# Macaron block on one core: three rounds of key tiles for causal attention, GpSimd's additions as steps, finer steps in a new order

## The chip, the core and the metric

The kernel runs on one core of a Trainium2 chip. Its engines work beside one another, each through its own queue in order: TensorE (PE in the rows; PEld is its weight load), VectorE (DVE), ScalarE (ACT), GpSimd (POOL) and SyncE (SP), which issues the transfers. They meet only at semaphores. The metric is the time of one execution on the device in us; smaller is better.

## The reference

Sixteen sequences of 512 tokens and 256 features in float32 go through six sub-layers with residuals. The reference, cut:

```python
x = x + 0.5 * L0_ffn(layernorm(x))     # A: 3 cycles of a small coupling network, exact gelu
x = x + L0_attn(layernorm(x))          # B: causal attention, 16 heads, rope, latent keys and values
x = x + 0.5 * L0_ffn(layernorm(x))     # C: as A
x = x + 0.5 * L1_ffn(layernorm(x))     # D: s = x @ Win; relu(s * W1 + b1), sum with W2; @ Wout
x = x + L1_attn(layernorm(x))          # E: attention with strided keys, then up, relu, down (E2), norm (E3)
x = x + 0.5 * L1_ffn(layernorm(x))     # F: as D

# in B
scores = jnp.einsum('bhqd,bhkd->bhqk', q, k) * scale
scores = jnp.where(causal[None, None], scores, -jnp.inf)
out = jnp.einsum('bhqk,bhkd->bhqd', jax.nn.softmax(scores, axis=-1), v)

# in D and F
h = relu(s[..., None] * W1 + b1)       # 64 features x 16 inner
g = jnp.einsum('btmh,mh->btm', h, W2) + b2
out = jnp.einsum('btm,md->btd', g, Wout) + bout
```

## The kernel before

The unit of work is one sequence `q` (512 tokens, four tiles of 128). A sub-layer is a chain of **steps** named by letters: `stats`, `normal` and `xt` normalize and transpose; `h1`, `h2`, `h3`, `tf`, `back` are the layers of A and C; `latent`, `kvt`, `turn`, `content`, `max`, `shift`, `exp`, `sum`, `divide`, `att`, `proj` are attention; `up`, `down`, `centre`, `scale` follow E; `inner` and `mout` are D and F.

The order is written by hand in the table `TURN`. `1:exp.B.3.0` is the step `exp` of B, heads' group 3, round 0, for the sequence one ahead of the turn's own. `all_steps` (L64) unrolls the table for all turns; so three or four sequences are under way at once, at different sub-layers. Every engine walks the same list and issues its part of each step; a step's parts on different engines are linked by semaphores. A step that stands earlier in the list stands earlier in every engine's queue that has a part in it.

PSUM has 8 banks. Scores and maxima take pairs of banks, in turns (0, 1) and (2, 3); the sums of a group accumulate in bank 4; all else takes 5, 6, 7 in turn. `content.B` puts the keys' contents into a pair of banks too. A step whose bank is not read out yet waits in `take`, and all of TensorE's queue with it.

Causal attention (B), for each of four groups of four heads: `max` finds each query's maximum, `shift` puts it into the queries, and then the keys are walked in tiles of 128, `kt` = 0 to 3. In `exp.B.g.kt` TensorE multiplies the key tile with the queries from `kt * 128` on (512, 384, 256, 128 columns), for two pairs of heads; ScalarE takes the exponentials into one of two buffers `PR`; GpSimd sets the triangle above the diagonal to zero (`causal`, L1271). `sum.B.g.kt` multiplies `PR` with the values and a column of ones (`VB`) and accumulates.

In D and F `inner` multiplies with `Win`; ScalarE computes eight Relus of 128x512 in a row from that bank (L1169), two inner features of each in a partition, and VectorE sums them with weights into `G` (L918), one behind the other; `mout` multiplies `G`.

GpSimd adds the biases of later steps to `X` and `XN` in place in its part of `xt` (`transposed`, L1229), 128x1024 in one instruction: one for D and F, two for E, two for E2. It also computes the powers for the norms (L1217), the rotated queries and keys (L1254) and the rounded copies `HI` from which the maxima are computed.

L465 is TensorE's helper `mm`, L476 its transposition. L1146 is the exponential, L1172 the Relu, L1104 and L1108 the copies of `content.B`, L1094 the copy of the latent, L855 its scaling, L927 the products into `G`, L815 `normalize`, L949 the first part of `down_added`, L1217 the power, L1233 GpSimd's addition for D and F.

Of the kernel before, what the change touches and what calls it, by code (L numbers as in the profile page):

```python
# [30 lines left out]
-1:exp.E.2.0 1:h3.A.1 0:proj.B 0:stats.C 1:tf.A.1 -1:max.E.1.1 0:normal.C -1:content.E.0 1:h1.A.2 -1:shift.E.1  # L31
-1:max.E.0.0 1:h2.A.2 0:xt.C 1:h3.A.2 -1:sum.E.3.0 -1:max.E.0.1 1:tf.A.2 0:h1.C.0 -1:max.E.0.2 -1:divide.E.3
1:back.A 1:stats.B -1:exp.E.1.0 0:h2.C.0 -1:max.E.0.3 -1:sum.E.2.0 0:h3.C.0 1:normal.B -1:exp.E.1.1 -1:shift.E.0
0:tf.C.0 -1:sum.E.1.0 1:xt.B -1:exp.E.0.0 -1:divide.E.2 -1:sum.E.1.1 1:latent.B -1:exp.E.0.1 1:turn.B.0.k
-1:sum.E.0.0 -1:exp.E.0.2 -1:sum.E.0.1 1:kvt.B 1:turn.B.0.q 1:content.B.0 -1:exp.E.0.3 -1:divide.E.1 0:h1.C.1
1:max.B.0.0 -1:sum.E.0.2 0:h2.C.1 1:max.B.0.1 -1:sum.E.0.3 0:h3.C.1 -1:divide.E.0 1:max.B.0.2 1:turn.B.1.k -1:att.E
1:v.B 1:shift.B.0 0:tf.C.1 1:exp.B.0.0 -1:proj.E 1:turn.B.1.q 1:exp.B.0.1 0:h1.C.2 -1:stats.E2 1:content.B.1
0:h2.C.2 -1:normal.E2 1:max.B.1.0 0:h3.C.2 -1:xt.E2 1:sum.B.0.0 0:tf.C.2 1:exp.B.0.2 -1:up.0 -1:up.1 1:sum.B.0.1
1:max.B.1.1 -1:up.2 0:back.C 1:max.B.1.2 0:stats.D 1:sum.B.0.2 -1:up.3 -1:up.4 1:exp.B.0.3 1:shift.B.1 1:turn.B.2.k
1:exp.B.1.0 1:sum.B.0.3 1:turn.B.2.q 0:normal.D 1:content.B.2 -1:up.5 1:exp.B.1.1 -1:up.6 1:max.B.2.0 0:xt.D -1:up.7  # L40
# [1 line left out]
-1:scale 1:sum.B.1.1 1:exp.B.1.3 -1:stats.F 0:mout.D 1:sum.B.1.2 1:exp.B.2.0 -1:normal.F 1:turn.B.3.k 1:sum.B.1.3
0:stats.E 1:exp.B.2.1 1:sum.B.2.0 -1:xt.F 1:turn.B.3.q 0:normal.E 1:exp.B.2.2 -1:inner.F 1:content.B.3 1:sum.B.2.1
1:exp.B.2.3 1:sum.B.2.2 1:max.B.3.0 -1:mout.F 1:max.B.3.1 0:xt.E 1:divide.B.1 1:sum.B.2.3 1:max.B.3.2 0:content.E.3
1:shift.B.3 2:stats.A 2:normal.A 0:v.E 1:exp.B.3.0 0:content.E.2 1:exp.B.3.1 1:sum.B.3.0 2:xt.A 1:exp.B.3.2 2:h1.A.0
# [1338 lines left out]
```

## Time and profile before

| | us |
|---|---|
| median of 3 runs | 3766.49 |
| lowest and highest | 3765.93, 3772.34 |
| the profiled execution | 3778.47 |
| its span, first to last instruction | 3776.5 |

| engine | busy us | share |
|---|---|---|
| TensorE | 3513.1 | 93% |
| VectorE | 2296.3 | 61% |
| ScalarE | 1934.1 | 51% |
| GpSimd | 957.0 | 25% |

A row of the timeline gives start, length, engine, line, operation, out<-in with shapes, count, and in brackets the time for which the engine had nothing to do before it and who ended that. Rows that follow one another closely are merged. Matmuls overlap, so a busy TensorE is not one at its peak. `PEclk` is the granted share of TensorE's full clock: 1.00 is 2.4 GHz, 0.50 is 1.2 GHz.

### The profile page before, as it was taken

What the parts mean: (1) busy time and instruction counts of PE and PEld (TensorE: products, weight loads), DVE (VectorE), ACT (ScalarE), POOL (GpSimd) and SP (SyncE); (2) the same over time, 40 slices, a digit from 0 to 9 for tenths busy, and PEclk for the clock granted to TensorE, in tenths of its full rate; (3) what the DMA queues carried; (4) which work ended last, traced back from release to release, by engine and by line L of the source; (5) the groups of instructions that cost most, each with busy time, mean ns of one, the idle gap of its engine ahead of it and who ended that gap; (6) DMA issues with size and microseconds to landing.
All of it is one profiled execution on the core that took longest, in us unless ns stands there. A gap on an engine that the chain in (4) does not pass through costs nothing.

```text
span 3776.5 us, 63466 instructions
## 1 busy us (share of the span) xinstructions
PE 3513.1 (93%) x24928; PEld 1994.7 (53%) x24928; DVE 2296.3 (61%) x4778; ACT 1934.1 (51%) x3075; POOL 957.0 (25%) x1037
## 2 busy tenths in 40 slices
PE   5778999999999999999999999999999999999966
PEld 3344555555555555555555555555555565555443
DVE  3446565666756666675666667566666756566442
ACT  2244645546464554646455464645546465554522
POOL 2213132231313223131322313123231313323111
PEclk8798999999999999999999999999999999999977
DMA  3000000000000000000000000000000000000000
GB/s 90 1 1 1 1 1 12 1 12 1 10 3 1 12 1 12 1 7 7 1 12 1 12 1 1 12 1 12 1 12 1 1 12 1 12 1 7 1 6 6
DMA packets 40884, 27.74 MB, mean 7 GB/s; under 512 B 19601, under 2 KB 39697, under 8 KB 40593
## 3 DMA queue, kind: packets, MB, share of 16 engines
q1 hardware_dynamic: 40592, 23.69, 2.2%
q8 instruction: 203, 3.33, 0.4%
q14 instruction: 89, 0.72, 0.1%
HBM read 15.30 MB, written 8.39 MB: 6 GB/s over the span
## 4 chain that ended last, share of the span: by engine, by line
PE 75%; DVE 19%; ACT 3%; issue 2%; POOL 1%; DVEq 0%; ACTq 0%; POOLq 0%
PE ps L465 67%; PE ps L476 7%; DVE G L927 3%; DVE XN L815 2%; DVE stats L806 2%; DVE MX L889 1%; DVE XN L868 1%; DVE MX L883 1%; DVE XN L865 1%; DVE X L969 1%; DVE XN L866 1%; DVE LT L855 1%; DVE mv L796 1%; DVE XN L960 1%; ACT L1146 1%
## 5 line engine op out<-in xcount | busy, mean ns | idle before, releaser
L1146 ACT ACTIVATE PR<-ps 128x1024 f32<-128x1024 f32 (+4 forms) x720 | 540.3, 795 | 604.9 <-PE ps L465 603.4
L465 PE MATMUL ps<-MAT 32*128 32x512 f32 (+5 forms) x4928 | 602.2, 520 | 68.0 <-ACT MAT L1108 52.1
L889 DVE TENSOR_REDUCE MX<-ps 128x2 f32<-128x1024 f32 (+3 forms) x512 | 392.2, 819 | 216.4 <-PE ps L465 214.2
L1217 POOL TENSOR_TENSOR rstd<-var,neg_half 128x4 f32<-128x4 f32 x144 | 150.1, 1042 | 1465.1 <-DVE var L798 1288.9
L465 PEld LDWEIGHTS ps<-MAT 32*128 32x128 f32 (+2 forms) x4928 | 275.7, 203 | 367.0 <-issue 237.5
L883 DVE TENSOR_REDUCE MX<-ps 128x2 f32<-128x1024 f32 (+6 forms) x256 | 219.7, 900 | 299.5 <-PE ps L465 299.5
L465 PE MATMUL ps<-XT,cn_w 128*128 128x256 f32 x1536 | 363.8, 390 | 11.5 <-DVE XT L826 10.8
L465 PE MATMUL ps<-other,cn_w 128*128 128x512 f32 (+2 forms) x1152 | 319.1, 481 | 14.9 <-ACT other L1066 7.6
L465 PEld LDWEIGHTS ps<-XT,cn_w 128*128 128x128 f32 x1536 | 289.7, 194 | 80.3 <-issue 22.4
L1275 POOL TENSOR_SCALAR_AFFINE_SELECT PR<-PR 128x512 f32<-128x512 f32 x256 | 178.9, 699 | 455.5 <-ACT PR L1146 455.1
L1254 POOL TENSOR_TENSOR MAT<-XN 128x512 f32<-128x512 f32 x128 | 163.7, 1279 | 478.4 <-DVE XN L868 478.4
L465 PE MATMUL ps<-HI 32*128 32x256 f32 (+4 forms) x3072 | 218.7, 374 | 45.1 <-DVE MX L889 23.8
L465 PE MATMUL ps<-XT,w_up 128*128 128x512 f32 x512 | 243.3, 610 | 1.0 <-ACT XT L1046 0.9
L815 DVE TENSOR_SCALAR XN<-X,mv,rstd 128x256 f32<-128x256 f32 x384 | 220.3, 635 | 25.3 <-POOL rstd L1217 23.9
L465 PE MATMUL ps<-w_down,other 128*128 128x256 f32 x1024 | 227.4, 380 | 0.0
L824 DVE TENSOR_TENSOR other<-other,XT 128x256 f32<-128x256 f32 x192 | 118.4, 617 | 171.8 <-ACT other L1089 171.8
L465 PEld LDWEIGHTS ps<-HI 32*128 32x128 f32 x3072 | 120.7, 197 | 179.7 <-issue 131.2
L465 PEld LDWEIGHTS ps<-w_down,other 128*128 128x128 f32 x1024 | 193.4, 190 | 33.8 <-issue 7.7
L1268 POOL CAST HI<-MAT 128x512 fp32r<-128x512 f32 (+3 forms) x256 | 156.3, 623 | 198.3 <-ACT MAT L1114 152.0
L1172 ACT ACTIVATE other<-ps,cols 128x512 f32<-128x512 f32 x256 | 174.9, 788 | 58.2 <-PE ps L465 58.2
L465 PE MATMUL ps<-XT,w_qk 128*128 128x512 f32 (+3 forms) x512 | 198.4, 535 | 0.8 <-ACT XT L1049 0.8
L465 PE MATMUL ps<-PR,VB 128*17 128x512 f32 (+3 forms) x2048 | 193.6, 457 | 1.5 <-POOL PR L1275 1.4
...
## 6 DMA issues: line engine op xcount, KB each, us to landing
...
```

The lines of the kernel that those rows point to most:

```text
L465: return pe.matmul(dst, lhsT, rhs, start=start, stop=stop, skip_group_check=True)
L476: last = pe.transpose(dst[:, t * P:(t + 1) * P], src(t), ident[:])
L815: last = dve.tensor_scalar(XN[:, c, t, :], src[:, t, :], mv[:, c, t, 0:1], rstd[:, c, t:t + 1], ALU.subtract, ALU.mult)
L824: dve.tensor_tensor(WT[:, a, tok], TF[:, a, tok], XT[:, c, 1, tok], ALU.mult)
L883: last = dve.tensor_reduce(MX[:, t0:t0 + len(parts), at], src[:, :, 0:len(parts) * nk].rearrange("p j (t k) -> p t j k", k=nk), AX_X, ALU.max)
L889: last = dve.tensor_reduce(MX[:, t, at], src[:, :, a:a + nk[pair]], AX_X, ALU.max)
L1146: freed(act.activation(PR[0:m, tile_of((s, q, g, kt)), 2 * pair:2 * pair + 2, q0:T], ps[0:m, b:b + 2, 0:T - q0], ACT.Exp, scale=SCALE[s]), ...
L1172: last = act.activation(U[:, area_of[s], j, :], src, ACT.Relu, scale=c_mw1[:, j:j + 1], bias=c_mb1[:, j:j + 1])
L1217: pool.tensor_tensor(rstd[:, c, :], var[:, c, :], neg_half[:], ALU.pow).then_inc(rstd_ready.sem, 1)
L1254: pool.tensor_tensor(dst, a, b, ALU.add).then_inc(rope_sum.sem, 1)
L1268: pool.tensor_copy(HI[:, content_tile((s, q, g), w, hi=True), 0:n], MAT[:, content_tile((s, q, g), w), 0:n]).then_inc(hi_ready.sem, 1)
L1275: pool.affine_select(out=p, in_=p, compare_op=ALU.is_ge, fill=0.0, base=0, pattern=[[0, 4], [1, P]], channel_multiplier=-1).then_inc(maske ...
```

## The change

Five things are changed together.

- **Rounds.** `exp_rounds` replaces the loop over `kt` in B: round 0 is key tile 0, round 1 tile 1, and round 2 holds tiles 3 and 2 side by side, 128 and 256 columns in one pair of banks. ScalarE takes its exponentials in one call for each pair of heads (2x384), GpSimd both triangles in one instruction, and `sum` goes through both tiles. The steps `exp.B.g.3` and `sum.B.g.3` are gone.
- **Relus.** `inner` keeps the multiplication; the eight Relus and the products on VectorE become four steps `relu.s.0` to `relu.s.3` of two each.
- **Coupling.** VectorE's part of `tf` becomes two steps `mix.s.k.0` and `mix.s.k.1`, one for each half of the tokens. `v.E` on TensorE becomes `part.E.0`, `part.E.1` and the rest.
- **Additions.** GpSimd's additions leave `xt` and become steps `bias.s.0` and `bias.s.1`, each for half the tokens (128x512). VectorE waits for the second half, or in `down` for its own.
- **Order.** `TURN` is written anew.

```diff
+def exp_rounds(s, g, T):
+    if s == "B":
+        return [(0, [(0, 0, 0)]), (P, [(1, P, 0)]), (P, [(3, 3 * P, 0), (2, 2 * P, P)])]
+    return [(0, [(t, 0, 0)]) for t in range(max(attention_shapes(s, T)[1][4 * g:4 * g + 4]))]
...
-1:divide.B.0 1:max.B.2.1 0:inner.D -1:down.0 1:max.B.2.2 -1:down.1 -1:centre 1:sum.B.1.0 1:exp.B.1.2 1:shift.B.2
+0:normal.D 1:max.B.2.0 0:xt.D -1:up.6 1:max.B.2.1 0:inner.D -1:up.7 0:relu.D.0 -1:down.0 1:max.B.2.2 0:relu.D.1
...
                     for pair in (0, 1):
...
                         dst = take(bank, "exp", s, q, g, r, pair, width=2)
-                        for a, b in parts:
-                            for n in range(2):
...
-                                last = mm(dst[0:m, n, 0:T - q0], columns, MAT[row, a, q0:T],
-                                          (a, b) == parts[0], (a, b) == parts[-1])
+                        for kt, q0, at in exp_rounds(s, g, T)[r][1]:
+                            for a, b in parts:
+                                for n in range(2):
...
+                                    last = mm(dst[0:m, n, at:at + T - q0], columns, MAT[row, a, q0:T],
+                                              (a, b) == parts[0], (a, b) == parts[-1])
...
-                        freed(act.activation(PR[0:m, tile_of((s, q, g, kt)), 2 * pair:2 * pair + 2, q0:T],
-                                             ps[0:m, b:b + 2, 0:T - q0], ACT.Exp, scale=SCALE[s]),
+                        freed(act.activation(PR[0:m, tile_of((s, q, g, r)), 2 * pair:2 * pair + 2, lo:T],
+                                             ps[0:m, b:b + 2, 0:T - lo], ACT.Exp, scale=SCALE[s]),
...
-                def inner(s, q):
+                def inner(s, q, i):
                     src = when_full(act, "s", s, q)
-                    for j in range(8):
+                    for j in (2 * i, 2 * i + 1):
...
-                def transposed(s, q):
-                    c = q % CH
+                def bias(s, q, n):
+                    x, xn = (t[:, q % CH, 2 * n:2 * n + 2, :] for t in (X, XN))
                     if s in "DF":
                         pool.wait_ge(xn_ready.sem, xn_ready.at(s, q))
-                        pool.tensor_tensor(X[:, c], X[:, c], bcast(bout_d), ALU.add).then_inc(biased.sem, 1)
+                        pool.tensor_tensor(x, x, bcast(bout_d), ALU.add).then_inc(biased.sem, 1)
+                        return
...
-                    p = PR[:, tile_of(("B", q, g, kt)), :, kt * P:(kt + 1) * P]
+                    lo, parts = exp_rounds("B", g, T)[r]
+                    n = len(parts)
+                    p = PR[:, tile_of(("B", q, g, r)), :, lo:lo + n * P].rearrange("p j (b k) -> p j b k", b=n)
```

ScalarE, in the middle of a turn, around the eight Relus of F (L1172 before, L1200 after). The exponentials are L1146 and L1174, `content.B.3` is L1104 and L1108, then L1131 and L1135. Before:

```order
L1146 ACTIVATE PR<-ps 128x2x384 x2
L1049 ACTIVATE XT<-ps 128x512 x2
L1146 ACTIVATE PR<-ps 128x2x256 x2
L1172 ACTIVATE other<-ps,cols 128x512 x8
L1104 ACTIVATE MAT<-ps 128x512
L1108 ACTIVATE MAT<-ps,cols 128x512
L1146 ACTIVATE PR<-ps 128x2x128 x2
```

After:

```order
L1174 ACTIVATE PR<-ps 128x1024 x2
L1200 ACTIVATE other<-ps,cols 128x512 x2
L1174 ACTIVATE PR<-ps 128x2x384 x2
L1200 ACTIVATE other<-ps,cols 128x512 x2
L1131 ACTIVATE MAT<-ps 128x512
L1135 ACTIVATE MAT<-ps,cols 128x512
L1200 ACTIVATE other<-ps,cols 128x512 x2
L1174 ACTIVATE PR<-ps 128x2x384 x2
L1200 ACTIVATE other<-ps,cols 128x512 x2
```

The row of eight is four pairs, with exponentials or the two copies of `content.B.3` behind each.

TensorE at the latent keys (`w_kv`) and their transposition (`ident,LT`, the step `kvt.B`). Before:

```order
L465 MATMUL ps<-w_kv,XT 128x64 x8
L465 MATMUL ps<-XT,w_q 128x512 x2
L465 MATMUL ps<-MAT 128x512 x4
L465 MATMUL ps<-XT,w_krope 128x512 x2
L465 MATMUL ps<-PR,VE 17x512 x4
L465 MATMUL ps<-MAT 128x512 x2
L465 MATMUL ps<-PR,VE 17x512 x4
L557 MATMUL ps<-ident,LT 128x128 x2
```

After:

```order
L478 MATMUL ps<-w_kv,XT 128x64 x8
L478 MATMUL ps<-XT,w_q 128x512 x2
L478 MATMUL ps<-MAT 128x512 x4
L478 MATMUL ps<-PR,VE 17x512 x4
L570 MATMUL ps<-ident,LT 128x128 x2
L478 MATMUL ps<-XT,w_krope 128x512 x2
```

The rotated keys (`w_krope`), an exponential's scores and a sum are no longer between them.

GpSimd from the last step of `D`'s norm to the rotation for the fourth group: powers (L1217, L1246), triangles (L1275, L1304), additions (L1233, L1262). Before:

```order
L1233 TENSOR_TENSOR X<-X,rows 128x1024
L1217 TENSOR_TENSOR rstd<-var,neg_half 128x4
L1275 AFFINE_SELECT PR<-PR 128x4x128 x2
L1217 TENSOR_TENSOR rstd<-var,neg_half 128x4
L1275 AFFINE_SELECT PR<-PR 128x4x128
L1254 TENSOR_TENSOR MAT<-XN 128x512
```

After:

```order
L1262 TENSOR_TENSOR X<-X,rows 128x512
L1246 TENSOR_TENSOR rstd<-var,neg_half 128x4
L1304 AFFINE_SELECT PR<-PR 128x4x128
L1304 AFFINE_SELECT PR<-PR 128x4x256
L1246 TENSOR_TENSOR rstd<-var,neg_half 128x4
L1262 TENSOR_TENSOR X<-X,rows 128x512
L1281 TENSOR_TENSOR MAT<-XN 128x512
```

The second half of the addition for D stands behind the power of F's norm (the second L1246), and a double triangle ahead of it.

## Rows read from the trace of the kernel before

**Rows 1.** The page, part 1: busy us, share and instructions of each engine.

```profile
PE 3513.1 (93%) x24928; PEld 1994.7 (53%) x24928; DVE 2296.3 (61%) x4778; ACT 1934.1 (51%) x3075; POOL 957.0 (25%) x1037
```

**Rows 2.** Windows: length, busy us of PE, PEld, DVE, ACT, POOL; clock, DMA, GB/s.

```profile
546.00:3426.00 2880.00, 2800.06 (x20280) 1592.88 (x20282) 1869.54 (x3866) 1583.67 (x2512) 769.99 (x819) 0.97 0.02 6
```

**Rows 3.** TensorE's waits in 546 to 3426: us, times, longest.

```profile
PE ps L465 <- ACT MAT L1108: 48.3, 13, 3.7
PE ps L465 <- DVE G L927: 11.0, 13, 1.5
PE ps L557 <- DVE LT L855: 8.0, 13, 0.6
```

**Rows 4.** Timeline of TensorE in one turn, at full clock and behind the wait.

```profile
1444.49 0.66 PE L476 MATMUL ps<-ident,MX 128*128 128x128 f32 x4
1445.07 0.84 PE L465 MATMUL ps<-PR,VB 128*17 128x384 f32 x8
1445.84 0.74 PE L465 MATMUL ps<-MAT 32*128 32x128 f32 x16
1446.51 1.99 PE L465 MATMUL ps<-m_out,G 128*128 128x256 f32 x8
...
1454.71 1.05 PE L465 MATMUL ps<-PR,VB 128*17 128x512 f32 x8
1455.69 1.09 PE L476 MATMUL ps<-ident,XN 128*128 128x128 f32 x8
...
1457.58 1.16 PE L465 MATMUL ps<-MAT 32*128 32x256 f32 x16
...
1467.27 1.22 PE L465 MATMUL ps<-MAT 32*128 32x128 f32 x8 [3.72 <-ACT MAT L1108]
...
1471.61 3.78 PE L465 MATMUL ps<-m_out,G 128*128 128x256 f32 x8 [0.71 <-DVE G L927]
```

**Rows 5.** Timeline of ScalarE in the same turn.

```profile
1454.80 1.51 ACT L1146 ACTIVATE PR<-ps 128x768 f32<-128x768 f32 x2 [0.87 <-PE ps L465]
...
1460.69 5.47 ACT L1172 ACTIVATE other<-ps,cols 128x512 f32<-128x512 f32 x8 [0.85 <-PE ps L465]
...
1466.01 0.64 ACT L1104 ACTIVATE MAT<-ps 128x512 f32<-128x512 f32 x1
...
1466.48 0.74 ACT L1108 ACTIVATE MAT<-ps,cols 128x512 f32<-128x512 f32 x1
```

**Rows 6.** Windows of 4 us in that turn; the clock is third from the end.

```profile
1464.00:1468.00 4.00, 0.73 (x6) 0.73 (x8) 3.86 (x7) 3.50 (x7) 1.91 (x4) 0.76 0.00 0
1468.00:1472.00 4.00, 3.29 (x39) 1.39 (x36) 3.86 (x5) 0.38 (x1) 1.57 (x2) 0.50 0.00 0
...
1488.00:1492.00 4.00, 4.00 (x22) 1.90 (x15) 0.00 (x0) 1.41 (x3) 0.00 (x0) 0.75 0.00 0
```

**Rows 7.** Timeline of all engines around the latent.

```profile
1565.09 1.94 PE L465 MATMUL ps<-XT,w_q 128*128 128x512 f32 x4
1565.29 0.38 ACT L1094 ACTIVATE LT<-ps 128x256 f32<-128x256 f32 x1 [0.97 <-PE ps L465]
...
1566.94 1.01 POOL L1217 TENSOR_TENSOR rstd<-var,neg_half 128x4 f32<-128x4 f32 x1 [11.25 <-DVE var L847]
1566.96 1.26 PE L465 MATMUL ps<-MAT 32*128 32x512 f32 x8
...
1572.07 1.77 DVE L855 TENSOR_SCALAR LT<-LT,rstd 128x64 f32<-128x64 f32 x4
```

**Rows 8.** Timeline: GpSimd's addition and the normalization beside it.

```profile
1459.66 2.35 POOL L1233 TENSOR_TENSOR X<-X,rows 128x1024 f32<-128x1024 f32 x1
1459.73 5.09 DVE L815 TENSOR_SCALAR XN<-X,mv,rstd 128x256 f32<-128x256 f32 x4
```

**Rows 9.** Timeline of VectorE a turn later: first addition of `down.1`, normalization of F.

```profile
1663.15 0.69 DVE L949 TENSOR_TENSOR XN<-ps,XN 128x512 f32<-128x512 f32 x1 [4.55 <-PE ps L465]
...
1672.85 1.70 DVE L815 TENSOR_SCALAR XN<-X,mv,rstd 128x256 f32<-128x256 f32 x4
```

More of the change, by code:

```diff
@@ L30 @@
 TURN = """
[L31 to L40, printed above, removed]
@@ L41 @@
-1:divide.B.0 1:max.B.2.1 0:inner.D -1:down.0 1:max.B.2.2 -1:down.1 -1:centre 1:sum.B.1.0 1:exp.B.1.2 1:shift.B.2
[L42 to L45, printed above, removed]
@@ L46 @@
-0:max.E.3.0 1:divide.B.2 1:sum.B.3.1 1:exp.B.3.3 2:h2.A.0 0:shift.E.3 0:max.E.2.0 2:h3.A.0 1:sum.B.3.2 1:sum.B.3.3
-2:tf.A.0 0:content.E.1 0:exp.E.3.0 1:divide.B.3 2:h1.A.1 0:shift.E.2 0:max.E.1.0 1:att.B 2:h2.A.1
+1:h3.A.2 -1:max.E.0.1 1:tf.A.2 -1:sum.E.2.0 1:mix.A.2.0 -1:max.E.0.2 0:h1.C.0 1:mix.A.2.1 -1:exp.E.1.0 1:back.A
+0:h2.C.0 1:stats.B -1:max.E.0.3 -1:sum.E.1.0 0:h3.C.0 -1:exp.E.1.1 1:normal.B -1:shift.E.0 -1:divide.E.2 1:xt.B
+0:tf.C.0 0:mix.C.0.0 -1:exp.E.0.0 -1:sum.E.1.1 -1:bias.E.0 1:latent.B -1:exp.E.0.1 -1:sum.E.0.0 1:kvt.B 0:mix.C.0.1
@@ new lines @@
+1:turn.B.0.k 1:turn.B.0.q 1:content.B.0 -1:sum.E.0.1 -1:exp.E.0.2 -1:exp.E.0.3 0:h1.C.1 -1:bias.E.1 1:max.B.0.0
+-1:divide.E.1 0:h2.C.1 1:max.B.0.1 -1:sum.E.0.2 -1:sum.E.0.3 1:max.B.0.2 0:h3.C.1 1:turn.B.1.k 0:tf.C.1 1:v.B
+-1:divide.E.0 1:shift.B.0 1:turn.B.1.q -1:att.E 1:exp.B.0.0 0:mix.C.1.0 -1:proj.E -1:stats.E2 0:mix.C.1.1
+1:exp.B.0.1 1:content.B.1 0:h1.C.2 -1:normal.E2 1:max.B.1.0 -1:xt.E2 0:h2.C.2 1:max.B.1.1 -1:up.0 0:h3.C.2
+-1:bias.E2.0 1:max.B.1.2 0:tf.C.2 1:sum.B.0.0 -1:up.1 0:mix.C.2.0 0:mix.C.2.1 -1:bias.E2.1 1:exp.B.0.2 1:shift.B.1
@@ new lines @@
+1:turn.B.2.k 1:turn.B.2.q 1:content.B.2 1:sum.B.0.1 1:exp.B.1.0 -1:up.2 0:back.C -1:up.3 -1:up.4 -1:up.5 0:stats.D
+0:normal.D 1:max.B.2.0 0:xt.D -1:up.6 1:max.B.2.1 0:inner.D -1:up.7 0:relu.D.0 -1:down.0 1:max.B.2.2 0:relu.D.1
+0:relu.D.2 0:relu.D.3 -1:down.1 1:sum.B.0.2 0:bias.D.0 -1:centre -1:scale 1:exp.B.1.1 1:sum.B.1.0 1:exp.B.1.2
+-1:stats.F 1:shift.B.2 1:divide.B.0 -1:normal.F 1:sum.B.1.1 1:sum.B.1.2 0:bias.D.1 0:mout.D 1:turn.B.3.k -1:xt.F
+1:exp.B.2.0 0:stats.E 1:turn.B.3.q -1:inner.F 0:normal.E -1:bias.F.0 -1:relu.F.0 1:exp.B.2.1 -1:relu.F.1
@@ new lines @@
+1:content.B.3 -1:relu.F.2 1:sum.B.2.0 1:exp.B.2.2 1:sum.B.2.1 1:divide.B.1 -1:relu.F.3 1:max.B.3.0 0:xt.E
+-1:bias.F.1 -1:mout.F 1:sum.B.2.2 1:max.B.3.1 0:part.E.0 0:part.E.1 0:v.E 1:max.B.3.2 0:content.E.3 1:shift.B.3
+2:stats.A 2:normal.A 1:divide.B.2 1:exp.B.3.0 0:content.E.2 1:exp.B.3.1 1:sum.B.3.0 2:xt.A 0:max.E.3.0 2:h1.A.0
+1:exp.B.3.2 0:content.E.1 2:h2.A.0 0:shift.E.3 0:max.E.2.0 2:h3.A.0 1:sum.B.3.1 1:sum.B.3.2 2:tf.A.0 2:mix.A.0.0
+0:content.E.0 2:mix.A.0.1 2:h1.A.1 0:shift.E.2 1:divide.B.3 0:max.E.1.0 2:h2.A.1 1:att.B 2:h3.A.1 0:max.E.1.1
@@ L48 @@
+2:tf.A.1 2:mix.A.1.0 2:mix.A.1.1 1:proj.B 0:exp.E.3.0 2:h1.A.2 1:stats.C 0:exp.E.2.0 0:shift.E.1 2:h2.A.2 1:normal.C
+0:max.E.0.0 0:sum.E.3.0 1:xt.C 0:divide.E.3
 """
@@ L683, in add_up @@
-                    if kt == depth(s, g, T) - 1:
+                    dst = take(b, "sum", s, q, g) if r == 0 else ps[:, b, :]
+                    lo, parts = exp_rounds(s, g, T)[r]
+                    for kt, q0, at in parts:
+                        for j in range(4):
+                            h = 4 * g + j
+                            if kt < tiles[h]:
+                                v = VB[:, kt, h, :] if s == "B" else VE[:, E_SLOT[kt] + h, :]
+                                last = mm(dst[32 * j:32 * j + HD + 1, q0:T], v,
+                                          PR[:, tile_of((s, q, g, r)), j, lo + at:lo + at + T - q0],
+                                          kt == 0, kt == tiles[h] - 1)
```

181 lines of the change are left out of this document (92 added, 89 removed).

## The prediction

> **What bounds the kernel now.** I read the busy shares first: TensorE works 93% of the span, every other engine much less [rows 1]. Then I cut the span in three: filling the pipeline (0 to 546 us), thirteen equal turns (546 to 3426 us, 2880 us, so 221.5 us each) and draining it. In the thirteen turns TensorE is busy 2800.06 of 2880 us at a mean clock of 0.97 [rows 2]. So a turn holds 6.1 us in which TensorE stands, and (1 - 0.97) x 221.5 = 6.6 us that it loses to the lower clock level (1.2 GHz instead of 2.4 GHz). The rest, about 209 us, is multiplication at full clock, and the change takes no multiplication away. The other 896.5 us of the span hold 3513.1 - 2800.1 = 713 us of TensorE's work [rows 1, 2] and 183 us of idle time, much more for each us, but with little work at hand they are chains of latency.
>
> Where the 6 us stand is in the waits [rows 3]: 48.3 of them, 3.7 in each turn, are one wait for `MAT<-ps` on ScalarE; 11.0 (0.85 a turn) are for the last product into `G` on VectorE; 8.0 (0.6 a turn) for the scaled latent `LT`. The timelines show the place [rows 4, 5]. ScalarE takes up the eight Relus of `inner.F` at 1460.69 and is held for 5.47 us. The contents of the heads' fourth group (`content.B.3`) have been multiplied meanwhile, but are copied out only at 1466.48 + 0.74 = 1467.22; they occupy the pair of banks that the second half of the round `exp.B.2.3` needs, and that half starts at 1467.27, 3.72 us late. A little later `mout.F` waits 0.71 us for `G`.
>
> The granted clock falls in exactly this gap: 0.76 in the four-us slice from 1464 on, 0.50 in the next [rows 6]. `mout.F`, eight rows of 128x256, takes 3.78 us there where the same form took 1.99 us at full clock [rows 4]. A second fall, 0.75 in 1488 to 1492 [rows 6], has no gap before it: TensorE shows no wait between `v.E` and it, only many short multiplications. The first fall lasts from about 1466 (0.76 of its slice is 1.9 us at half clock) over the slow `mout.F`, which ends at 1475.4: 9 to 10 us, some 2.5 of them idle. So 3.4 to 3.8 us a turn are lost in it, I take 3.7, and the remainder, 2.9 us, belongs to the second.
>
> **The change, part by part.**
>
> *Relus in four steps.* ScalarE's row of eight becomes four pairs with exponentials and `content.B.3` between them. One Relu takes 5.47 / 8 = 0.68 us [rows 5], so a pair 1.4 us. After TensorE has ended `content.B.3`, ScalarE has one pair ahead of the copies and then the two copies (0.64 and 0.74 us): 2.75 us. TensorE meanwhile does a sum (1.05) and the first half of the merged round ((1.16 + 0.74) / 2 = 0.95) [rows 4]: 2.0 us. A wait of about 0.75 us is left of 3.72. Next, `max.B.3.0` needs both pairs of banks: ScalarE has a pair of Relus and the two merged exponentials, 1.4 + 1.51 = 2.9 us [rows 5], TensorE covers 0.95 + 0.84 (sum) + 0.66 (`divide`) = 2.45 [rows 4]: 0.5 us. Then `mout.F` needs the last pair and one more product on VectorE, 1.4 + 0.8 (taken a little above ScalarE's 0.68 for a call of the same shape) = 2.2; `max.B.3.0` (about 0.9) and `xt.E` (1.09) [rows 4] cover 2.0: 0.3 us. Together 1.6 us where 3.72 + 0.85 = 4.6 stood: 3.0 us less a turn.
>
> *The latent.* The order puts `kvt.B` directly behind `latent.B`, `exp.E.0.1`, `sum.E.0.0`; `turn.B.0.k` follows instead of preceding. Before, VectorE had the scaling queued behind that rotation: it was ready at 1566.94 + 1.01 = 1567.95 and ran at 1572.07 [rows 7]. Without it the chain from the end of the first latent product is ScalarE's copy at 1565.29, the power to 1567.95, the scaling 1.77 and start-up, so 4.6 us. TensorE has for cover the queries' latent (1.94), an exponential's scores (1.26) [rows 7] and a sum (1.05), so 4.2 us. A wait of 0.4 to 0.45 instead of 0.6: nothing to speak of, though both chain and cover halved.
>
> *Three rounds instead of four.* Key tiles 3 and 2 go into one pair of banks (128 + 256 columns). TensorE does the same multiplications. ScalarE saves one start in each pair: the 512-wide and 256-wide calls become one of 768, 1.51 us for the two heads' pairs [rows 5]; a start costs a few tenths of a us, 8 of them in a turn, so 1 to 2 us of an engine that is half idle. Off the path: priced at zero. GpSimd's triangle of the last round is twice as long; it lies between the exponential and the group's last sum. For groups 0, 2 and 3 the order leaves over 3 us of multiplications there; for group 1 (`sum.B.1.2`) it just covers: 0.2 us a turn lost.
>
> *GpSimd's additions in halves, as steps.* One addition took 2.35 us. In [rows 8] VectorE's four normalizations that run beside it took 5.09 us; four others took 1.70 [rows 9]. Halves of 1.2 us block shorter. The normalizations that feed TensorE have 1 to 2 us in reserve in the new order, so neither gain nor loss is booked; bounds are 0 to +2 us a turn. The Trainium skill, SBUF — State Buffer, "SBUF: two separate sides", says that GpSimd and VectorE take turns at one pair of ports, each holding it for a whole instruction. By that rule, which the 5.09 us agrees with, halving frees nothing in total and speaks against the change: two halves can meet two different normalizations, 1.2 us each. Were both on TensorE's path, the sum would be 14 x 2.4 = 34 us worse, 3719.
>
> *The rest of the order.* I went through the new turn with the durations of the old one, step by step, and found no wait over 0.3 us besides those named: `exp.B.3.0` on `shift.B.3` 0.2, `tf.A.1` 0.1, `max.E.0.2` 0.2 (VectorE still reducing `max.E.0.1`), `divide.E.3` and `tf.A.2` 0.1 each; 0.7 in all. The old turn had 0.8 of such waits (6.1 - 3.7 - 0.85 - 0.6, rounded). For what such a walk overlooks I add 0.5 us.
>
> Sum of the idle time in a new turn: 1.6 + 0.45 + 0.2 + 0.7 + 0.5 = 3.5 us against 6.1: 2.6 us less. No single gap is over 1 us, so I expect the first fall of the clock to go with its gap: 3.7 us less. The second has the same short multiplications around `v.E` in the new order (`max.B.3.1`, `v.E`, `max.B.3.2`, `content.E.3`, two transposes) and stays. Makes 6.3 us a turn, and I take 5.8, since the mean clock is only given to a hundredth (0.005 is 1 us a turn).
>
> The place with both steps occurs in the thirteen turns and once more in the draining part: 14 x 5.8 = 81 us. In filling and draining, steps of other sequences are missing and chains are bare. `turn.B.g.k`, `turn.B.g.q` and `content.B.g` stand nearer to `max.B.g.0` there, which costs 1 to 2 us a group in two turns; the merged rounds and `xt.E` moved ahead of the last wait for `G` give a few us back. I book zero and keep -8 to +10.
>
> The profiled execution has 3778.5 us (its span and 2 us around it): 3697 after. Of the median of the runs shown, 3766.5, the same 81 us off give **3685 us**, 2.2% less. For this form alone the range is 3665 to 3705.
>
> **The rivals.**
>
> *A. The clock still falls.* For it: the second fall has no gap before it, so short multiplications suffice, and the new order puts eleven us of them (from `max.B.3.1` to `divide.B.2`) together with small waits just before. Against it: the first fall follows 3.72 us of standing still in every turn. If it stays, only the idle time is won: 14 x 2.6 = 36 us, and 3730. The Trainium skill, TensorE: Matmul & The Clock Gate, "A second HAM failure mode: psum-queue depth-cycling", tells of small idle times between groups that make the clock swing without one long gap; by that rule this rival is the likelier, and the second fall agrees with it.
>
> *B. Both falls go.* If the second one is an after-effect of the first (both come within 25 us in each turn), another 2.9 us a turn goes: 81 + 41 = 122 us, 3645. Against: the drop in 1488 follows 10 us of full clock.
>
> *C. Slower: the power of `F`'s norm.* VectorE's chain from `down.1` to the normalized `F` took 1663.15 to 1674.55, 11.4 us [rows 9], with 13 us of cover on TensorE. In the new order TensorE has about 12 us there, and GpSimd's queue has, ahead of that power, the half addition for `D`, two triangles (one double), and right behind it the other half, released at the moment in which VectorE normalizes. The reserve is 0.5 to 1.7 us. Each further us goes into TensorE's path, and a wait like the old one (3.7 us) costs its fall of the clock as well, 3.7. That is the point from which it decides: below, the 5.8 us gained outweigh it, from 3.7 on they don't. With 4 us it is 14 x (7.7 - 5.8) = 27 us over: 3793. For it: nearly every queue is in order, and a walk has an error of a us at the end of 220.
>
> *D. The rows stay what they are.* ScalarE could reach `content.B.3` as late as before if the exponentials ahead of it wait for TensorE in turn. Then only waits are swapped: 3766 +- 7.
>
> **How the numbers follow.** Forecast 0.52, A 0.20, B 0.10, C 0.12, D 0.06. The range reaches from B to the far side of A: 3643 to 3738, which leaves out C, D and a little of the ends. A measurement of this kernel tells 0.2% (7.5 us) from no change: faster 0.82, same 0.06, slower 0.12.
>
> **What would show it.** Right: a turn of 215 to 216 us in place of 221.5; no wait for `MAT<-ps` over 1 us and 0.5 to 1 us in its place; TensorE idle 3 to 4 us a turn; the clock at 1.00 around `content.B.3` and one fall behind `v.E`; mean clock 0.98 to 0.99 in the even part; `LT` waits of about 0.5; ScalarE's busy time down by 15 to 30 us, TensorE's down by the clock alone. Wrong: any wait of over 2 us that recurs each turn, above all at `xt.F` on the normalization or at `max.B.g.0` on `HI`; a clock that falls at other places, or the first fall without its gap (A).

## The result, and the profile after

| | before | after |
|---|---|---|
| median of 20 runs each, us | 3773.18 | 3765.47 |
| lowest and highest | 3765.89, 3781.9 | 3757.81, 3766.4 |
| profiled execution, us | 3778.47 | 3765.83 |

The ratio is 0.9974, with a 95% interval of 0.9966 to 0.9982: 0.26% faster, where 2.2% (3685 us, 3643 to 3738) was forecast. The time lies outside the range. The sign is right, the size is a tenth of the forecast. This part and the experiments look for the other 80 us; most of them turn out to be there, behind one pair of instructions.

The page of the new kernel, part 1, answers to [rows 1]:

```profile
PE 3497.9 (93%) x24928; PEld 2034.2 (54%) x24928; DVE 2277.2 (61%) x4778; ACT 1914.9 (51%) x2947; POOL 958.1 (25%) x1069
```

The thirteen equal turns now lie in 530 to 3393 us. Windows of that stretch, columns as in [rows 2]:

```profile
530.00:3393.00 2863.00, 2777.27 (x20255) 1620.78 (x20254) 1848.49 (x3862) 1565.96 (x2406) 768.89 (x845) 0.98 0.02 6
```

A turn is 220.2 us (before 221.5). TensorE stands for (2863 - 2777.27) / 13 = 6.6 us of it, more than the 6.1 of before, and loses (1 - 0.98) x 220 = 4.4 us to the clock instead of 6.6 (the clock is given to a hundredth, which is 2.2 us here). TensorE's waits in this stretch, against [rows 3]:

```profile
PE ps L478 <- DVE G L954: 43.0, 13, 3.3
PE ps L489 <- DVE XN L843: 8.8, 13, 0.7
PE ps L478 <- DVE MX L915: 7.4, 26, 0.3
PE ps L478 <- POOL PR L1304: 4.9, 13, 0.4
PE ps L489 <- ACT other L1200: 4.6, 13, 0.4
```

The wait of 3.7 us for `content.B.3`'s read-out is gone from the list, as forecast. In its place stands one of 3.3 us, in every turn, of `mout.F` for the last product into `G` on VectorE. It was forecast at 0.3. TensorE's timeline shows the place, which answers to the end of [rows 4]:

```profile
1464.01 3.68 PE L478 MATMUL ps<-m_out,G 128*128 128x256 f32 x8 [3.31 <-DVE G L954]
```

What VectorE and GpSimd did in the 13 us before it is read from the chain of waits in a later turn (start, us, engine and line), from GpSimd's power down to `mout.F`:

```profile
1889.92 1.00 POOL rstd L1246
...
1890.95 0.52 DVE XN L843
1891.46 0.76 issue
1892.22 2.79 DVE XN L843 x3
1895.01 0.82 DVE G L952
...
1895.85 0.99 DVE G L954
...
1896.86 0.76 DVE G L954
...
1898.44 1.48 DVE G L954
...
1899.94 1.65 DVE G L954
...
1901.61 0.27 DVE rden L925
...
1901.90 0.43 DVE ATN L930
...
1903.15 0.76 DVE G L954
...
1903.96 6.08 PE ps L478 x49
```

And GpSimd's timeline in the same stretch:

```profile
1890.88 1.26 POOL L1281 TENSOR_TENSOR MAT<-XN 128x512 f32<-128x512 f32 x1
1892.28 0.61 POOL L1286 CAST HI<-MAT 128x512 fp32r<-128x512 f32 x1
1892.85 1.32 POOL L1262 TENSOR_TENSOR X<-X,rows 128x512 f32<-128x512 f32 x1
1894.13 0.73 POOL L1304 TENSOR_SCALAR_AFFINE_SELECT PR<-PR 128x512 f32<-128x512 f32 x1
1894.92 1.36 POOL L1295 CAST HI<-MAT 128x512 fp32r<-128x512 f32 x2
1898.24 1.12 POOL L1304 TENSOR_SCALAR_AFFINE_SELECT PR<-PR 128x1024 f32<-128x1024 f32 x1 [1.96 <-ACT PR L1174]
1899.33 1.70 POOL L1262 TENSOR_TENSOR X<-X,rows 128x512 f32<-128x512 f32 x1
```

From the power on, VectorE has no pause: four normalizations of `E`, eight products, a division. A product beside nothing takes 0.76 us. The one beside the double triangle takes 1.48, the one beside the second half of the addition 1.65; the three last normalizations, with the first half among them, 2.79. The whole chain takes 13.0 us from 1890.95 on. So the engines don't meet only at semaphores, as the opening said: GpSimd and VectorE lengthen each other here. GpSimd's second half takes 1.70 us, where two halves in y1 (below) take 2.50. It isn't ScalarE that `mout.F` waits for: its last two Relus end at 1899.45.

```profile
1897.93 1.52 ACT L1200 ACTIVATE other<-ps,cols 128x512 f32<-128x512 f32 x2
```

The clock falls at two places still. Windows of 2 us around `mout.F` and behind `v.E` (clock third from the end), against [rows 6]:

```profile
1462.00:1464.00 2.00, 0.00 (x0) 0.00 (x0) 1.90 (x4) 0.00 (x0) 0.00 (x0) 1.00 0.00 0
1464.00:1466.00 2.00, 2.00 (x5) 1.62 (x6) 2.00 (x2) 0.00 (x0) 0.00 (x0) 0.52 0.00 0
1466.00:1468.00 2.00, 2.00 (x17) 1.20 (x19) 1.21 (x3) 0.00 (x0) 0.00 (x0) 0.63 0.00 0
...
1474.00:1476.00 2.00, 2.00 (x52) 1.54 (x51) 0.24 (x1) 0.67 (x4) 0.00 (x0) 0.58 0.62 216
1476.00:1478.00 2.00, 2.00 (x6) 1.35 (x6) 1.71 (x4) 0.31 (x1) 0.24 (x1) 0.50 0.00 0
1478.00:1480.00 2.00, 2.00 (x3) 0.57 (x2) 0.00 (x0) 0.00 (x0) 0.00 (x0) 0.50 0.00 0
1480.00:1482.00 2.00, 1.71 (x13) 1.38 (x11) 0.81 (x2) 0.69 (x1) 0.61 (x1) 0.72 0.00 0
```

A slice at 0.52 has (1 - 0.52) x 2 x 2 = 1.9 us at 1.2 GHz. So in this turn the first fall is 3.4 us, directly behind the new gap, and the second 6.8 us. The turns differ. Over all thirteen, the first fall lasts 3.4 or 6.8 us, 4.7 in the mean (before 9.7), and the second 5.2 in the mean (before 5.5): the first became shorter, the second stayed.

### The profile page after: what moved, and what is told of

Read it like the earlier page. It is cut to its first block, busy times and chain, and to the rows that moved or that the text cites. A ratio compares the mean times of both kernels' runs of the same rounds, so it can differ in the third digit from the quotient of the medians.

```text
span 3763.9 us, 63193 instructions
## 1 busy us (share of the span) xinstructions
PE 3497.9 (93%) x24928; PEld 2034.2 (54%) x24928; DVE 2277.2 (61%) x4778; ACT 1914.9 (51%) x2947; POOL 958.1 (25%) x1069
## 4 chain that ended last, share of the span: by engine, by line
PE 78%; DVE 13%; ACT 4%; issue 2%; POOL 2%; DVEq 0%; POOLq 0%; ACTq 0%
PE ps L478 72%; PE ps L489 6%; DVE G L954 3%; DVE XN L843 3%; DVE MX L915 2%; ACT PR L1174 2%; DVE MX L909 2%; DVE stats L834 1%; POOL PR L1304 1%; POOL rstd L1246 1%; DVE X L861 1%; ACT ATT L1192 0%; DVE G L952 0%; ACT other L1093 0%; DVE MAT L921 0%
## 5 line engine op out<-in xcount | busy, mean ns | idle before, releaser
L1174 ACT ACTIVATE PR<-ps 128x1024 f32<-128x1024 f32 (+3 forms) x592 | 522.4, 931 | 308.4 <-PE ps L478 306.0
L478 PE MATMUL ps<-MAT 32*128 32x512 f32 (+5 forms) x4928 | 580.2, 491 | 13.0 <-DVE MAT L921 3.8
L1246 POOL TENSOR_TENSOR rstd<-var,neg_half 128x4 f32<-128x4 f32 x144 | 150.1, 1043 | 1375.5 <-DVE var L826 1236.1
L478 PEld LDWEIGHTS ps<-MAT 32*128 32x128 f32 (+2 forms) x4928 | 289.1, 196 | 246.5 <-issue 159.6
L478 PE MATMUL ps<-XT,cn_w 128*128 128x256 f32 x1536 | 365.8, 392 | 13.7 <-DVE XT L853 10.4
L921 DVE SCALAR_TENSOR_TENSOR MAT<-ps,MAT 128x512 f32<-128x512 f32 x128 | 88.2, 689 | 346.8 <-PE ps L489 346.2
L1304 POOL TENSOR_SCALAR_AFFINE_SELECT PR<-PR 128x512 f32<-128x512 f32 (+1 forms) x192 | 166.2, 865 | 430.5 <-ACT PR L1174 430.5
L1295 POOL CAST HI<-MAT 128x512 fp32r<-128x512 f32 (+3 forms) x256 | 146.9, 588 | 452.7 <-ACT MAT L1141 451.5
L1183 ACT ACTIVATE AO<-ps 128x512 f32<-128x512 f32 x128 | 76.4, 597 | 350.4 <-PE ps L478 350.4
L843 DVE TENSOR_SCALAR XN<-X,mv,rstd 128x256 f32<-128x256 f32 x384 | 210.2, 609 | 49.2 <-POOL rstd L1246 48.7
L478 PEld LDWEIGHTS ps<-HI 32*128 32x128 f32 x3072 | 120.1, 195 | 212.7 <-issue 139.1
L478 PE MATMUL ps<-XT,w_qk 128*128 128x512 f32 (+3 forms) x512 | 221.5, 585 | 0.0
L1082 ACT ACTIVATE other<-ps,cols 128x512 f32<-128x512 f32 x192 | 121.5, 684 | 182.8 <-PE ps L478 182.8
```

Source lines behind the costliest of these rows:

```text
L478: return pe.matmul(dst, lhsT, rhs, start=start, stop=stop, skip_group_check=True)
L843: last = dve.tensor_scalar(XN[:, c, t, :], src[:, t, :], mv[:, c, t, 0:1], rstd[:, c, t:t + 1], ALU.subtract, ALU.mult)
L1082: freed(act.activation(H1[:, area_of[s], m, :], src, ACT.Gelu, bias=c_b1[:, m:m + 1]), "h1", s, q, k, m)
L1174: freed(act.activation(PR[0:m, tile_of((s, q, g, r)), 2 * pair:2 * pair + 2, lo:T], ps[0:m, b:b + 2, 0:T - lo], ACT.Exp, scale=SCALE[s]), ...
L1246: pool.tensor_tensor(rstd[:, c, :], var[:, c, :], neg_half[:], ALU.pow).then_inc(rstd_ready.sem, 1)
L1295: pool.tensor_copy(HI[:, content_tile((s, q, g), w, hi=True), 0:n], MAT[:, content_tile((s, q, g), w), 0:n]).then_inc(hi_ready.sem, 1)
```

## The experiments

Every kernel was timed in five rounds beside the kernel before. "Turn" is the median length of thirteen turns in the profiled execution, taken from the starts of every second multiplication with `m_in`; by this measure before is 221.1 and after 220.3. The x, y and z kernels ran on three different chips, so between these groups the ratios are the better comparison. Where the time at 1.2 GHz is given for a turn, it is the sum of the stretches with a granted clock of 0.50 over the thirteen turns, divided by 13: 15.2 us before and 10.0 after.

| kernel | median us | ratio to before, 95% | turn us |
|---|---|---|---|
| x1_mout_late | 3795.29 | 1.0066 (1.0049 to 1.0084) | 221.9 |
| x0_old_order_split | 3788.2 | 1.0044 (1.0030 to 1.0059) | 221.8 |
| x2_old_order_merged | 3790.55 | 1.0048 (1.0032 to 1.0064) | 221.8 |
| x3_small_bias | 3689.38 | 0.9784 (0.9766 to 0.9801) | 214.9 |
| y1_bias_F_early | 3694.6 | 0.9792 (0.9778 to 0.9807) | 214.9 |
| y2_old_order_bias_F_early | 3742.57 | 0.9918 (0.9904 to 0.9933) | 217.8 |
| y3_v_E_apart | 3691.4 | 0.9785 (0.9770 to 0.9799) | 215.1 |
| y4_kt_outer | 3688.9 | 0.9777 (0.9764 to 0.9790) | 215.0 |
| z1_relus_in_a_row | 3789.25 | 1.0050 (1.0037 to 1.0062) | 221.9 |
| z2_one_half_early | 3727.79 | 0.9888 (0.9873 to 0.9903) | 217.1 |
| z3_both | 3675.91 | 0.9751 (0.9738 to 0.9764) | 214.4 |
| z4_divide_late | 3692.07 | 0.9796 (0.9783 to 0.9810) | 214.9 |

**Is it `mout.F`'s place?**

```diff
--1:bias.F.1 -1:mout.F 1:sum.B.2.2 1:max.B.3.1 0:part.E.0 0:part.E.1 0:v.E 1:max.B.3.2
+-1:bias.F.1 1:sum.B.2.2 1:max.B.3.1 0:part.E.0 0:part.E.1 0:v.E -1:mout.F 1:max.B.3.2
```

> The new kernel with one step moved: mout.F stands behind v.E instead of ahead of sum.B.2.2. Theory 1 (the VectorE chain of normal.E and the eight products into G ends 3.3 us after TensorE arrives at mout.F, and nothing else hangs on it): sum.B.2.2, max.B.3.1 and v.E (about 4.5 us at full clock) cover it, the wait for G is below 0.3 us, the clock's fall right behind that wait (3.3 us at half clock, 1.65 lost) goes too: 14 x (3.3 + 1.65) = 69 us less than the new kernel, about 3696. Theory 2 (VectorE itself is the queue that is late, and its next customers, the reductions of max.B.3.1 and the additions to X, take over the wait): the idle time shows up at max.B.3.2 or its transposition, and the time is 3750 to 3766.

Measured: 3795.29, slower than both kernels. Theory 2 has the cause right, but not the size (3750 to 3766) nor the step: the wait shows up at `max.B.3.1`, one step earlier than it said. The largest of TensorE's waits in the turns:

```profile
PE ps L478 <- DVE MX L915: 72.7, 39, 5.0
```

And on VectorE's timeline, the last products and the reductions of `max.B.3.0` behind them:

```profile
1474.34 1.54 DVE L954 SCALAR_TENSOR_TENSOR G<-other,cols,G 128x512 f32<-128x512 f32 x2
1475.91 2.36 DVE L915 TENSOR_REDUCE MX<-ps 128x2 f32<-128x1024 f32 x2
```

`max.B.3.1` needs the banks that these reductions read out, and they stand in VectorE's queue behind the products. To move the consumer that waits doesn't help when the whole queue is late: the wait went to the next customer and became 5.0 us.

**Is it GpSimd beside VectorE?**

```diff
-                        pool.tensor_tensor(x, x, bcast(bout_d), ALU.add).then_inc(biased.sem, 1)
+                        if s == "F":
+                            x, b = x[:, :, 0:8], bcast(bout_d)[:, :, 0:8]
+                        else:
+                            b = bcast(bout_d)
+                        pool.tensor_tensor(x, x, b, ALU.add).then_inc(biased.sem, 1)
```

> The new kernel, but GpSimd's two additions for F take 16 columns instead of 512, so 240 of 256 features lack F's output bias. Theory (GpSimd beside VectorE lengthens normal.E from 1.4 to 4.06 us and the products from 0.8 to 1.15): normal.E about 2.8 us, mout.F's wait for G 1.9 instead of 3.3, time 14 x 1.4 = 20 us less than the new kernel, 3745. Rival (the other GpSimd operations in the same stretch, the rotations, the casts and the triangles, take their toll all the same, or the length of VectorE's instructions doesn't hang on GpSimd): less than 5 us, 3760 to 3766.

As built, it leaves out F's output bias for 248 of the 256 features, not 240: 8 features for each of two tokens in a partition are the 16 columns.

Measured: 3689.38. The mechanism is right and its size was put at a quarter: 76 us less, not 20. VectorE's chain takes 10.3 us instead of 13.0, the wait for `G` is

```profile
PE ps L478 <- DVE G L954: 8.0, 13, 0.6
```

so 2.7 us less a turn. The clock has one fall in each turn instead of two, of 3.4 us in ten of the thirteen, which is 4.2 us of a turn at 1.2 GHz instead of 10.0; `mout.F` runs in 1.99 us. A turn is 5.4 us shorter, some 2.6 of them idle time and the rest clock. The expectation put the wait that is left at 1.9 us instead of 0.6, and it left out the clock.

GpSimd's own queue gets shorter by this too, but `mout.F` waits for `G`, which VectorE makes, and it is VectorE's rows that became shorter. The complete computation, with the additions at another place, shows the same:

```diff
-...  0:bias.D.1 0:mout.D ... 0:normal.E -1:bias.F.0 -1:relu.F.0 ... 0:xt.E -1:bias.F.1 -1:mout.F
+...  0:bias.D.1 -1:bias.F.0 -1:bias.F.1 0:mout.D ... 0:normal.E -1:relu.F.0 ... 0:xt.E -1:mout.F
```

> The new kernel, complete, with GpSimd's two additions for F moved ahead: right behind normal.F and bias.D.1, where VectorE has a pause before the rotations for group 3. Theory 1 (what cost the new order 76 us was only that these additions stand beside normal.E and the products into G): as x3_small_bias, mout.F's wait for G 0.6 us, one fall of the clock in each turn, 3690 plus or minus 8. Theory 2 (the additions are paid for wherever they stand, since VectorE then rotates later and xt.F, turn.B.3.q and stats.E with it): half of the gain at most, 3725 or more.

Measured: 3694.6, theory 1. At the new place GpSimd's two halves run beside VectorE's additions out of PSUM and its rotations, and VectorE doesn't notice them. From the timelines:

```profile
1635.16 2.50 POOL L1262 TENSOR_TENSOR X<-X,rows 128x512 f32<-128x512 f32 x2 [1.20 <-DVE XN L843]
```

```profile
1635.00 1.27 DVE L967 TENSOR_TENSOR X<-ps,X 128x512 f32<-128x512 f32 x2
1636.37 0.69 DVE L891 TENSOR_TENSOR XN<-ps,rope_sin 128x512 f32<-128x512 f32 x1
```

The additions take 0.64 us each, as alone. Later in the same turn the chain is 3.09 us for the normalizations, 0.53 and 4.35 for six products, 0.7 for the division and 1.54 for the last two: 10.3 us. The 3.09 still hold 0.76 us in which VectorE stands without a wait that the profile shows, beside the rotation's addition (1.26 us on GpSimd at 1642.67):

```profile
1642.73 0.52 DVE XN L843
1643.24 0.76 issue
1644.01 1.82 DVE XN L843 x3
```

**Which of the two halves?** Here only `bias.F.0` is moved as in y1; `bias.F.1` stays in front of `mout.F`.

> The new kernel with the first half of the addition for F moved ahead and the second left in place, behind xt.E, where it runs beside the last products into G. It tells the two halves apart. If most of the loss comes from the first half, beside normal.E (1.0 us there and the products' first one 0.4 us): mout.F's wait for G about 1.6 us and the time near 3715. If it comes from the second half: the wait stays over 2.5 us and the time over 3745. If the clock needs a gap of over 2 us ahead of mout.F to fall there: one fall a turn and under 3720 in the first case.

Measured: 3727.79, half of the way. `mout.F`'s wait is 1.5 us (19.5 us in 13 turns), so the first half was worth 1.8 us of the chain and the second 0.9. The expectation of 3715 was somewhat too good: with a gap of 1.5 us ahead of `mout.F` the clock fell twice in some turns (0.50 in the slice 1670 to 1672) and once in others, and the turns vary from 215.8 to 219.0 us.

**The order without the Relus' split.** Based on y1:

```diff
-0:normal.E -1:relu.F.0 1:exp.B.2.1 -1:relu.F.1 1:content.B.3 -1:relu.F.2 1:sum.B.2.0 1:exp.B.2.2 1:sum.B.2.1 1:divide.B.1 -1:relu.F.3 1:max.B.3.0
+0:normal.E 1:exp.B.2.1 -1:relu.F.0 -1:relu.F.1 -1:relu.F.2 -1:relu.F.3 1:content.B.3 1:sum.B.2.0 1:exp.B.2.2 1:sum.B.2.1 1:divide.B.1 1:max.B.3.0
```

> As y1_bias_F_early (3694.6), with the eight Relus of F in a row again, behind exp.B.2.1 and ahead of content.B.3. Theory (the gain of the new order is the wait of 3.7 us that the split of the Relus takes away, with its share of the clock): the wait for content.B.3's read-out is back with 3 to 4 us in each turn and the clock falls behind it, 14 x (3 to 6) = 42 to 84 us more than y1, 3737 to 3779. Rival (the waits in y1 hang on VectorE's chain alone, and ScalarE's order is of no matter): under 10 us more.

Measured: 3789.25, 95 us more than y1, above even the theory's end. TensorE's wait is the old one again:

```profile
1466.88 2.93 PE L478 MATMUL ps<-MAT 32*128 32x128 f32 x16 [3.82 <-ACT MAT L1135]
```

and the clock has two falls in the turn, of 10 and 7 us (1464.6 to 1474.9 and 1481.7 to 1488.5). So the split of the Relus is what the new order lives on; it is worth 2.6% (z1 against y1) where VectorE's chain is short. What it is worth with the long chain, no run shows.

**The old order with short chains.** The old order and the four rounds (as x0, below), with the two additions for F right behind `normal.F`.

> The old order and the four rounds (as x0_old_order_split), with the two additions for F moved ahead in the same way. Theory (in the old order ScalarE's row of eight Relus and the wait of 3.7 us for content.B.3 hide VectorE's long chain, so a shorter chain is worth only the wait for G behind it): the wait of 3.7 us stays, the wait of 1.0 us for G goes, 10 to 14 us less than x0_old_order_split, about 3776. Rival (GpSimd's additions beside VectorE cost as much here): 40 us less or more.

Measured: 3742.57, 46 us under x0: the rival. The wait of 3.7 us stays, the one of 1.0 us goes. The rest is clock: the fall behind the gap is 6.8 us long instead of 10.2, and the second one is gone in eight of the thirteen turns. In the theory I had again priced a wait without the clock.

**The parts of the change alone.**

> The new kernel's code, but the old order of steps and the old four rounds: the Relus are in a row again, the coupling's halves too, and GpSimd's additions stand right behind xt as two halves of 128x512. What is left of the change are the halves of the additions. If halving costs or gains nothing, as I booked: 3773 plus or minus 8, as the kernel before. If two halves meet more of VectorE's work than one whole: 3 to 15 us more.

Measured: 3788.2, 0.44% above before. So it isn't the first case (no change); it lies at the upper end of the second (3 to 15 us more). TensorE's waits are nearly those of before (48.2 for `content.B.3`, and 13.5 instead of 11.0 for `G`). A turn has 16.5 us at 1.2 GHz instead of 15.2; the second fall, from 1486.4 to 1493.3 in one turn, lasts 6.8 us in twelve of thirteen turns, before in eight. So the new code in the old order costs some 17 us (0.44%) and gives nothing. The halves of the additions are in it, but so are the other steps that were split, and no run takes these apart; why the clock stays down longer, I can't say.

> As x0_old_order_split, with the rounds of key tiles 2 and 3 merged at the place of round 2, so the merged round alone. Prediction: TensorE does the same multiplications, price zero, 3773 plus or minus 8. Rival: a merged round takes TensorE 2.2 us where the two apart took 1.8, so 0.4 us in each of 64 groups, about 26 us more than x0, 3799. A third: the round is now ahead of content.B.3, the wait of 3.72 us for content.B.3's read-out moves to max.B.3.0 with other cover, which can give or take 2 us a turn, 28 us either way; then the wait's row tells it apart from the length of the round.

Measured: 3790.55, the same as x0 within the intervals. The wait of 3.7 us has moved, as the third case says: `max.B.3.0` waits 3.4 us for GpSimd's copy of `content.B.3` now, and `sum.B.2.2` 1.3 us for the double triangle. The merged round is longer than priced. In the new kernel, against 1.16 and 0.74 us in [rows 4]:

```profile
1435.12 2.25 PE L478 MATMUL ps<-MAT 32*128 32x128 f32 x32
```

These 0.3 to 0.4 us, four times a turn, are 1.2 to 1.6 us that the prediction had at zero. That x2 is no slower than x0 doesn't speak against it: a turn of x2 has 13.1 us at 1.2 GHz, one of x0 16.5. To see whether it is the alternation of short and long multiplications:

```diff
-                    for pair in (0, 1):
+                    for kt_n, pair in ([(n, p) for n in range(len(tiles_in)) for p in (0, 1)]):
...
-                        for kt, q0, at in exp_rounds(s, g, T)[r][1]:
+                        for kt, q0, at in tiles_in[kt_n:kt_n + 1]:
```

> As y1_bias_F_early, but in a merged round both pairs of heads are multiplied with key tile 3 first and then both with tile 2, instead of pair by pair. A merged round takes 2.14 us (32 multiplications at 67 ns), where the two rounds apart took 0.67 and 1.11 (16 at 42 ns and 16 at 69 ns). Theory (it is the change between short and long multiplications in the middle that costs): 1.8 us again, 0.35 us less in 64 groups, 22 us less than y1, minus what ScalarE waits longer for the first pair. Rival (it costs nothing that anyone waits for, or ScalarE's later start eats it): plus or minus 8 us of y1.

Measured: 3688.9, 5.7 us less than y1, with intervals that overlap. The round is shorter in two of the four groups:

```profile
1465.53 1.69 PE L478 MATMUL ps<-MAT 32*128 32x128 f32 x32
```

and 2.25 us in group 1 as before, which no run explains; in group 2 the second half waits 0.67 us for `content.B.3`. In two rounds of four the order of the multiplications costs 0.45 us, 0.9 us a turn; the time shows hardly any of it: the turn is 215.0 us against 214.9. The clock took it back: its one fall lasts 6.8 us in each of the thirteen turns, in y1 3.4 in nine of them, which is 6.8 us of a turn at 1.2 GHz against 4.5.

**The fall that is left.**

```diff
-0:xt.E -1:mout.F 1:sum.B.2.2 1:max.B.3.1 0:part.E.0 0:part.E.1 0:v.E 1:max.B.3.2
+0:xt.E 0:part.E.0 0:part.E.1 -1:mout.F 1:sum.B.2.2 1:max.B.3.1 0:v.E 1:max.B.3.2
```

> As y1_bias_F_early, with the short multiplications of v.E taken apart: part.E.0 and part.E.1 ahead of mout.F, the rest of v.E behind max.B.3.1. Theory (the fall of the clock that is left stands behind a long stretch of short multiplications; broken up by mout.F, the stretch no longer drops it, and the parts cover the 0.6 us of the wait for G): 2.1 + 0.6 us less in each turn, 14 times, 38 us less than y1, 3652. Rival (the fall comes all the same, a few us later, and the reductions on VectorE come later than TensorE wants them): 0 to 15 us more than y1.

Measured: 3691.4, the same as y1 and far from the theory's 3652. The fall behind `v.E` (3.4 us in nine turns of y1 and 6.8 in four; in one of the long ones `content.E.3` took 4.32 us instead of 2.44) is gone and one of 3.4 us has come in ahead of it in each turn, on `mout.F`:

```profile
1439.35 3.35 PE L478 MATMUL ps<-m_out,G 128*128 128x256 f32 x8
```

The wait for `G` is gone, but `part.E.0` waits 0.8 us for ScalarE's copies of `XT`. The fall moved with the short multiplications.

> y4_kt_outer (3688.9) with v.E taken apart as in y3_v_E_apart. y3 was 3 us under y1, y4 6 us. If they add up: 3686. If the fall of the clock only moves from one stretch to another: 3689 plus or minus 4.

Measured: 3675.91, better than either and than their sum: 0.9751, the fastest version of this study, by the ratios 2.2% below the kernel after the change. Its turns are 212.7 and 214.4 us with one of 217.4 now and then. That two steps of 3 and 6 us give 19 together (15 by the ratios) was not expected by either case. The clock is part of it: ten falls in thirteen turns and 3.2 us of a turn at 1.2 GHz, where y4 has 6.8; why some turns have none, no run shows.

> y4_kt_outer with divide.B.1 behind relu.F.3, so that VectorE makes the last two products ahead of it (0.7 us) and G is ready that much earlier. Theory (mout.F's wait of 0.6 us is VectorE's chain alone): the wait goes, 14 x 0.6 = 8 us less, 3681. Rival (the bank that divide.B.1 reads comes free 1.5 us later, and xt.E or max.B.3.0's shift waits for that): 0 to 20 us more.

Measured: 3692.07, the rival: the wait for `G` is exchanged for one of 1.5 us, of the same `mout.F`, on the bank that `divide.B.1` reads.

## Why the prediction was wrong

**The step that failed** is the pricing of GpSimd beside VectorE at zero, and with it the 0.3 us for `mout.F`. The prediction found the 5.09 us in [rows 8] and the 1.70 in [rows 9], and then booked "neither gain nor loss", since the normalizations that feed TensorE had 1 to 2 us in reserve. It asked of the normalization of `E` only when `xt.E` needs it. But behind it in the same queue stand the eight products, and `mout.F` needs the last of these. Their end was taken from ScalarE's last Relu plus one product ("the last pair and one more product"), as if VectorE kept up. A sum over VectorE's queue with the prediction's own figures, and 0.7 us for the division, would have shown that it can't: 5.09 us of normalizations, 8 x 0.8 = 6.4 of products and the 0.7 are 12.2 us from the power on, and TensorE arrives at `mout.F` 9.7 us after it (1900.65 in the new trace). Without the contention it is 10.3 us and a wait of 0.6: the forecast of 0.3 was nearly right for a VectorE left alone. The old kernel didn't show it, because the wait of 3.72 us for ScalarE stood ahead of the same chain; the 0.71 us for `G` in [rows 4] were its end, visible above the cover. As an estimate from these rows, the old chain would have left TensorE a wait of 3.72 + 0.71 = 4.4 us once ScalarE's was gone, less what the new order puts in front of `mout.F`. Both ends of the bound (0 and +2 us a turn) were written down; measured were 2.7 us of chain and, with the clock, 5.4 us a turn.

The Trainium skill, SBUF — State Buffer, "SBUF: two separate sides", gives the shared pair of ports to whichever of the two engines starts first, for a whole instruction, and says (under "Who interferes with whom") that an instruction of VectorE with at most one input in SBUF, outside its two-port modes, doesn't contend with GpSimd. The traces agree on both sides: 1.48 and 1.65 us for a product of 0.76 beside GpSimd, and 0.64 us undisturbed for the additions with one input in PSUM. The prediction's figure by this rule, 2.4 us a turn and 3719, was nearer to the 2.7 us of chain than the zero that I took.

**Relus in four steps: right.** No wait for `content.B.3`'s read-out over 1 us is left. The second half of the merged round starts some 0.7 us late (2.96 us for a row of 2.25), as the 0.75 said; `max.B.3.0` waits for nothing (0.5 forecast). z1 against y1 shows the worth where VectorE's chain is short: 95 us.

**Latent: priced a little too high.** Forecast 0.4 to 0.45, and no wait for `LT` appears.

**The rest: nearly right as a sum.** TensorE's idle time without `mout.F`'s is 6.6 - 3.3 = 3.3 us a turn, where 3.5 - 0.3 = 3.2 were forecast. Its parts are others: `xt.B` waits 0.7 for its normalization and `xt.E` 0.4 for ScalarE, neither foreseen, `sum.B.1.2` 0.4 for the triangle (forecast 0.2), and the 0.5 of `max.B.3.0` and the 0.45 of the latent didn't come. The 0.7 us inside the merged round's row isn't counted as idle in the 3.3; with it TensorE stands some 4.0, 0.8 more than forecast. (The old turn's small waits, put at 0.8, are 0.95 by the prediction's own figures; no other sum uses them.) In y1 TensorE stands 4.1 us a turn (the prediction's band was 3 to 4).

**The merged round: wrong, small.** "TensorE does the same multiplications" holds for their number, not for their time: 2.1 to 2.25 us for 1.8. What ScalarE saves came as forecast: 19 us less of busy time, where 15 to 30 were given.

**The clock: right in sign, sized wrong in this kernel, right in y1.** The prediction's split of what the clock cost before, 3.7 and 2.9 us, fits the falls of 9.7 us (some 2.5 of them idle) and 5.5 us that the thirteen turns have in the mean. The first fall didn't go, since its gap didn't: it is 4.7 us in the mean. The second stayed, as forecast (5.2). With the gap gone (x3, y1) one fall a turn is left and the turn is 214.9 us; the prediction had 215.7 and 3685 us for it, y1 has 3694.6 and x3 3689.4.

**The rivals.** A (the clock still falls, 3730) is half of what happened, with a different cause: its 2.6 us of idle time weren't won either. D (waits only swapped, 3766) is what happened by the number, 3765.47, and had 6%. It was argued with ScalarE's queue; it came by VectorE's. C's mechanism (`F`'s power late) did not appear: `xt.F` waits for nothing.
